# A fused two-layer model on one Trainium2 core: a third score bank and moved pieces in the attention, and the scan's scaling by beta on GpSimd

## The chip, the cores and the metric

The kernel runs as one program on one core of a Trainium2 chip. The metric is the device time of one execution in microseconds (us), from its start to its end; lower is better. The core has TensorE (PE, with its weight loads shown apart as PEld), VectorE (DVE), ScalarE (ACT), GpSimd (POOL) and SyncE (SP, whose queue starts most transfers).

## The reference

Two adaptive-norm layers run one after the other on x of 2048 rows by 512. Layer 0 is a causal attention with 16 heads of 32 and then a mixture of experts; layer 1 is a delta-rule scan with 16 heads of 128 and then a ternary product. The change touches the attention of layer 0 and the scan of layer 1:

```python
# layer 0, attention
scores = jnp.einsum('bhqd,bhkd->bhqk', q, k) / math.sqrt(D)
scores = jnp.where(causal, scores, -jnp.inf)
attn = jax.nn.softmax(scores, axis=-1)
op = jnp.einsum('bhqk,bhkd->bhqd', attn, v)
# layer 1, scan over time
S = S * jnp.exp(gt)[..., :, None]
u = (vt - jnp.einsum('bhk,bhkv->bhv', kt, S)) * bt[..., None]
S = S + kt[..., None] * u[..., None, :]
ot = jnp.einsum('bhk,bhkv->bhv', qt, S)
```

## The kernel before

The phases run one after the other, with a barrier between them: the projection, the attention (L438), its output and the router, the experts, the shared expert, the inputs and projections of the scan, the scan (L1822) and the ternary product. Every engine has its own written list of work; semaphores join them.

**Attention.** A pair of heads is loaded at a time (two sets of buffers, b = 0 and 1), and its 2048 queries are taken in four groups g of 512. A group of a pair is a unit i; four turns of a loop take eight units each. A slot i runs four stages of different units at once: the plain scores of unit i with their maxima on VectorE (`s` and `m`), the maxima turned to rows (`mt`, for unit i-1), the turned scores, their exp and the values product of unit i-2 (`t`, `pv`), and the output of unit i-3 (`ev`, `ot`). The plain scores cost g+1 chunks for each of 8 blocks, so a slot has the scores of group g and the values of group g-2. `s` writes one of two PSUM banks psS (L632), which VectorE's reduce (L724) frees; `t` (L654, L655) writes one of two banks psT, which ScalarE's exp (L695) frees; `pv` (L668) collects in psO, which ScalarE copies to oS (`ev`, L700). `mt` multiplies the maxima's three bfloat16 parts by the identity into bank psM (L641), and ScalarE copies the result, widened, into q1 (L688), where the turned scores of a later slot use it. `ot` turns oS into bank psX (L674) and VectorE divides (L745, L748). GpSimd cuts the later keys (L612). All eight PSUM banks are in use. `slot` writes the order by hand: `ev` and `ot` of unit i-3, then `mt` of unit i-1, then the scores and values, which `merged` spreads over the slot by their lengths (`LENGTH`). The first score product of a pair waits for all 14 loads of that pair (q0, k0: eight; q1, k1: four; values: two; `LOADS`), and everything on TensorE waits first for `s_made`, the rows of k1 that VectorE makes (L718).

**Scan.** 16 chunks of 128 rows by four groups j of four heads are 64 steps m. A step runs four stages of different m: `a_*` (prepare m), `s_*` (invert the 16 x 16 blocks of m-1 on GpSimd), `b_*` (join these to the whole inverse, m-2) and `c_*` (use, m-3). `AT` gives each piece its place in a step, and each engine does its pieces in that order. In `a_level` TensorE multiplies kpq by kx (L2020), VectorE decays kpq (L2253) and kx (L2257) for the next level and keeps the first four levels in nm (L2268); ScalarE keeps the last three (L2131). VectorE makes kpq at the start of a step (`a_start`, L2236). `a_end` on VectorE (place 0.82, L2275) scales the first half of nm by beta; `a_out` on SyncE (L1967) then stores it to nb_scr and loads its diagonal blocks to blk (L1972), and GpSimd's `s_block` (L2199 to L2209) inverts them; `s_back` returns the result, which `b_y` uses a step later. GpSimd's other work of a step is `a_start` (zero nm, L2186; q times k, L2190) at -0.04 and `c_r` (decay of the state, L2214) at 0.16. `a_diag` on TensorE (L2009) uses q times k. Every fourth step `c_out` on VectorE (0.815, L2337 and L2339) adds the output product (L2106) to x.

## Time and profile before

| | us |
|---|---|
| median of 3 runs | 5112.23 (5111.98 to 5116.05) |
| profiled execution | 5117.66 |
| its span, first to last instruction | 5115.9 |
| TensorE busy | 4515.3 (88%) |
| VectorE busy | 3046.0 (60%) |
| ScalarE busy | 1885.8 (37%) |
| GpSimd busy | 1471.0 (29%) |
| mean granted TensorE clock | 0.954 of full |

A row of a timeline has the start and the duration in us, the engine, the line in the kernel, the operation, what it writes and reads, and in brackets how long the engine was idle before it and what ended that. A row of waits has who waited for whom, the sum in us, how often, and the longest. TensorE's end times are modelled, with the pipeline's tail in them, so it can be short of its pace while it counts as busy. The weight loads run ahead of the products, so their waits start earlier.

### The profile page before, as it was taken

What the parts mean: (1) busy time and instruction counts of PE and PEld (TensorE: products, weight loads), DVE (VectorE), ACT (ScalarE), POOL (GpSimd) and SP (SyncE); (2) the same over time, 40 slices, a digit from 0 to 9 for tenths busy, and PEclk for the clock granted to TensorE, in tenths of its full rate; (3) what the DMA queues carried; (4) which work ended last, traced back from release to release, by engine and by line L of the source; (5) the groups of instructions that cost most, each with busy time, mean ns of one, the idle gap of its engine ahead of it and who ended that gap; (6) DMA issues with size and microseconds to landing.
All of it is one profiled execution on the core that took longest, in us unless ns stands there. A gap on an engine that the chain in (4) does not pass through costs nothing. (4 is left out here: it accounts for less than half of the span.)

```text
span 5115.9 us, 72563 instructions
## 1 busy us (share of the span) xinstructions
PE 4515.3 (88%) x20895; PEld 2683.9 (52%) x20963; DVE 3046.0 (60%) x5332; ACT 1885.8 (37%) x3553; POOL 1471.0 (29%) x2934
## 2 busy tenths in 40 slices
PE   8958888887689899988999997799999999999987
PEld 4522222232456444443444443677777777777773
DVE  4454444452411111237999998678777777778765
ACT  2223444443223200027888887122222222222222
POOL 0000000000211000004444444355545545545540
PEclk9879999999899999989999998699999999999998
DMA  4261313132422300003433434322323322323321
GB/s 173 74 167 30 96 30 96 30 112 80 147 81 66 132 25 25 17 5 96 116 115 112 119 115 119 114 79 80 84 75 81 86 76 80 85 75 80 86 56 50
DMA packets 728931, 429.92 MB, mean 84 GB/s; under 512 B 171633, under 2 KB 677105, under 8 KB 727217
## 3 DMA queue, kind: packets, MB, share of 16 engines
q1 hardware_dynamic: 562112, 322.04, 21.9%
q10 hardware_dynamic: 158400, 78.66, 5.4%
q0 software_dynamic: 8240, 27.01, 1.6%
q8 instruction: 92, 1.51, 0.1%
q14 instruction: 87, 0.70, 0.0%
HBM read 241.21 MB, written 186.38 MB: 84 GB/s over the span
## 5 line engine op out<-in xcount | busy, mean ns | idle before, releaser
L724 DVE TENSOR_REDUCE a_mx<-a_psS 128x1 f32<-128x512 f32 (+3 forms) x640 | 366.4, 607 | 404.3 <-PE a_psS L634 245.1
L1791 DVE SCALAR_TENSOR_TENSOR p_acc<-p_pre,p_cw,p_acc 128x512 f32<-128x512 f32 x576 | 559.5, 971 | 41.2 <-DVE p_acc L1789 1.4
L2020 PE MATMUL d_psL<-d_kpq,d_kx 128*128 128x128 f32 x3072 | 446.7, 290 | 76.6 <-DVE d_kx L2257 75.9
L2020 PEld LDWEIGHTS d_psL<-d_kpq,d_kx 128*128 128x128 f32 x3072 | 386.7, 197 | 114.8 <-issue 80.5
L695 ACT ACTIVATE a_pT<-a_psT 128x512 f32<-128x512 f32 (+3 forms) x640 | 321.3, 530 | 299.4 <-PE a_psT L655 294.0
L2253 DVE TENSOR_TENSOR d_kpq<-d_kpq,d_tot 128x512 f32<-128x512 f32 x384 | 274.9, 716 | 107.5 <-PE d_psL L2020 106.9
L612 POOL TENSOR_SCALAR_AFFINE_SELECT a_pT<-a_pT 128x128 f32<-128x128 f32 x256 | 73.5, 292 | 859.8 <-ACT a_pT L695 859.0
L2205 POOL TENSOR_TENSOR d_inv<-d_inv,d_tmp 32x14 f32<-32x14 f32 (+6 forms) x896 | 293.7, 328 | 70.2
L632 PE MATMUL a_psS<-a_k,a_q 128*128 128x512 bf16 (+3 forms) x607 | 211.8, 364 | 101.0 <-DVE a_mx L724 57.9
L2203 POOL TENSOR_TENSOR d_tmp<-d_inv,d_blk 32x14 f32<-32x14 f32 (+6 forms) x896 | 276.7, 309 | 70.1
L2131 ACT ACTIVATE d_nm<-d_psL 16x128 f32<-16x128 f32 (+2 forms) x448 | 153.4, 342 | 338.8 <-PE d_psL L2020 335.8
L668 PE MATMUL a_psO<-a_pT,a_vx 128*64 128x512 f32 (+3 forms) x1280 | 267.0, 540 | 0.0
L1371 DVE TENSOR_TENSOR x_at<-x_psU,x_sg 128x512 f32<-128x512 f32 x44 | 30.4, 691 | 380.0 <-PE x_psU L1320 380.0
L2268 DVE COPY_PREDICATED d_nm<-d_mT,d_psL 128x512 f32<-128x512 uint8 x256 | 253.8, 992 | 0.0
L654 PE MATMUL a_psT<-a_q,a_k 128*128 128x512 bf16 (+3 forms) x605 | 216.1, 358 | 39.9 <-ACT a_pT L695 34.4
L2106 PE MATMUL d_psY<-d_wo,d_yo 128*128 128x512 f32 x512 | 238.6, 609 | 3.4 <-DVE d_yo L2331 2.9
L2038 PE MATMUL d_psB<-d_Tm,d_nm 128*128 128x64 f32 x1536 | 205.0, 277 | 36.5 <-ACT d_TT L2145 31.8
L1654 PE MATMUL p_psk<-hk,p_w 128*128 128x512 f32 x512 | 231.7, 595 | 0.0
L655 PE MATMUL a_psT<-a_q,a_k 96*128 96x512 bf16 (+3 forms) x640 | 226.7, 355 | 4.5 <-issue 2.1
L1654 PE MATMUL p_psv<-hk,p_w 128*128 128x512 f32 x512 | 230.2, 592 | 0.0
L1654 PE MATMUL p_psq<-hk,p_w 128*128 128x512 f32 x512 | 230.2, 592 | 0.0
L2038 PEld LDWEIGHTS d_psB<-d_Tm,d_nm 128*128 128x128 f32 x1536 | 189.1, 194 | 47.0 <-issue 42.9
(327 smaller groups left out, 9005.0 us busy)
## 6 DMA issues: line engine op xcount, KB each, us to landing
kda_scr<-p_ob SPq DMA_DIRECT2D x320, 256.0 KB, 2.6
d_X<-kda_scr ACTq DMA_DIRECT2D x300, 256.0 KB, 3.9
xs_scr<-a_zeros SPq DMA_DIRECT2D x17, 2048.0 KB, 17.3
nb_scr<-d_nm SPq DMA_DIRECT2D x64, 256.0 KB, 2.3
d_Tm<-tm_scr SPq DMA_DIRECT2D x64, 256.0 KB, 3.0
d_TB<-tb_scr SPq DMA_DIRECT2D x64, 256.0 KB, 3.3
qk_scr<-q_parts SPq DMA_DIRECT2D x8, 1536.0 KB, 6.9
a_q<-qk_scr SPq DMA_DIRECT2D x48, 256.0 KB, 4.8
```

The costliest lines, as they stand in the source:

```text
L668: pe.matmul(psO[i % 2][64 * j:64 * j + 64, D - w:D], vx[:, b, kb, j, :], pT[:, n % NP, 0:w], start=(kb == 0), stop=(kb == KEYS(i) - 1)).th ...
L695: act.activation(pT[:, n % NP, 0:w], psT[j][:, 0:w], ACT.Exp, scale=SC).then_inc(s_ex.sem, 1)
L724: dve.tensor_reduce(mx[:, i % 2, j * 4 + qb, c:c + 1], psS[n % 2][:, 0:keys(i, qb, c)], AX, ALU.max).then_inc(s_mx.sem, 1)
L1654: ins = pe.matmul(psQ[t][:, :], w[:, b, IDX[t], k, :], K.hk[:, k, cols], start=(k == 0), stop=(k == KC - 1))
L1791: ins = dve.scalar_tensor_tensor(acc[:, j0, :], src, cw[:, j0, bass.ds(h, 1), j], acc[:, j0, :], ALU.mult, ALU.add)
L2020: ins = pe.matmul(psL[(l + 1) % 2][:, h, :], (kx[:, h, :] if l else X[:, j, 0, h, :]), rhs, start=True, stop=True)
L2038: ins = pe.matmul(psB[0][:, h, 0:HP], nm[:, j, h, 0, :], first(Tm[:, j % 2, h, :], i), start=True, stop=True)
L2106: ins = pe.matmul(flat, yo[:, h, :], wo[:, j * G + h, :], start=(j == 0 and h == 0), stop=(j == NQ - 1 and h == G - 1))
L2203: cp.done(pool.tensor_tensor(part, bc(inv[:, 0:n, n], 2, shape), bc(blk[:, n, n + 1:], 1, shape), ALU.mult))
L2205: ins = pool.tensor_tensor(inv[:, 0:n, n + 1:], inv[:, 0:n, n + 1:], part, ALU.subtract)
L2253: dve.tensor_tensor(view, view, bc(bc(old[:, :, 0], 1, [P, 2, G * n]), 3, [P, 2, G * n, s]), ALU.mult).then_inc(s_kp.sem, 1)
L2268: dve.copy_predicated(out, msk, dat).then_inc(s_Lc.sem, 1)
```

## The change

In the attention: psM gives up its own bank and shares psX; the freed bank is a third psS, and score products, reduces and their semaphores go round three. `mt` and `ot` leave the head of the slot: `merged` now places `mt` at one sixth and `ot` at five sixths of it (`rest_of_slot` and `most_of_slot` are empty items that only set the place). As the bank is shared, `mt` waits for VectorE's division of unit i-3, and `ot` for ScalarE's copy of the maxima of unit i+2. The loads of a pair are counted on two semaphores: eight (q0, k0) for the first score product, six (q1, k1, values) for the first turned score.

In the scan: `a_end`'s scaling by beta moves from VectorE to GpSimd, at the same place 0.82, between the inversion of m-1 and the next step's zeroing. It waits for ScalarE's last level copy.

```diff
--- before.py
+++ after.py
@@ -489,13 +489,16 @@
         rinv = sb("rinv", [P, 4, 2])
         zeros = sb("zeros", [P, D])
         ps = lambda n: ctx.enter_context(nc.psum_tensor("a_ps" + n, [P, D], F32))
-        psS = [ps("S0"), ps("S1")]
+        psS = [ps("S0"), ps("S1"), ps("S2")]
+        NS = len(psS)
         psT = [ps("T0"), ps("T1")]
         psO = [ps("O0"), ps("O1")]
-        psM, psX = ps("M"), ps("X")
+        psX = ps("X")
+        psM = psX
         sem = lambda n: Signal(ctx, nc, "a_" + n).sem
         s_const, s_made, s_zero = sem("constants"), sem("constants_made"), sem("zeros_made")
         s_in = [sem(f"pair_loaded{i}") for i in range(2)]
+        s_late = [sem(f"rests_and_values_loaded{i}") for i in range(2)]
         s_S, s_mx = Count(sem("scores"), lambda i: 8 * chunks(i)), Count(sem("score_max"), lambda i: 8 * chunks(i), 2)
         one = lambda i: 1
         s_mp, s_mt, s_mr = Count(sem("max_parts"), one), Count(sem("max_turned"), one, 2), Count(sem("max_rows"), one, 1)
@@ -516,7 +519,7 @@
                     out += [("pv", kb - 2)]
             return out + [("pv", KEYS(i) - 2)]
 
-        LENGTH = {"pv": 12, "t": 2}
+        LENGTH = {"pv": 12, "t": 2, "rest_of_slot": 2, "most_of_slot": 2}
 
         def merged(parts):
             out = []
@@ -529,8 +532,9 @@
 
 
             def slot(it, i, stages=(0, 1, 2, 3)):
-                todo = [(i - 3, "ev"), (i - 3, "ot")] * (3 in stages) + [(i - 1, "mt")] * (1 in stages)
-                todo += merged([(i, scores(i))] * (0 in stages) + [(i - 2, values(i - 2))] * (2 in stages))
+                todo = [(i - 3, "ev")] * (3 in stages)
+                todo += merged([(i, scores(i))] * (0 in stages) + [(i - 2, values(i - 2))] * (2 in stages)
+                               + [(i - 1, [("mt",), ("rest_of_slot",)])] * (1 in stages) + [(i - 3, [("most_of_slot",), ("ot",)])] * (3 in stages))
                 turn = it
                 if not isinstance(it, int):
                     reg = eng.alloc_register(f"a_turn{i}")
@@ -562,7 +566,8 @@
 
         place = lambda i: ((i // NG) % 2, i % NG)
         block = ctx.block(nc)
-        LOADS = 14 * 16
+        LOADS = 8 * 16
+        LATE = 6 * 16
 
         @block.sync
         def _(sp):
@@ -576,9 +581,9 @@
                         sp.wait_ge(s_made, 1)
                     for i, part in enumerate(parts):
                         heads = A["qk_scr"][part, bass.ds(h * D0 + at, 2 * D0), :].rearrange("(j d) t -> d j t", d=D0)
-                        sp.dma_start(to[(row + i) * D0:(row + i + 1) * D0, b, :, :], heads).then_inc(s_in[b], 16)
+                        sp.dma_start(to[(row + i) * D0:(row + i + 1) * D0, b, :, :], heads).then_inc((s_in if row == 0 else s_late)[b], 16)
                 for j in range(2):
-                    sp.dma_start(vx[:, b, :, j, 0:D0], A["v_scr"].rearrange("(n p) c -> p n c", p=P)[:, :, bass.ds((h + j) * D0, D0)]).then_inc(s_in[b], 16)
+                    sp.dma_start(vx[:, b, :, j, 0:D0], A["v_scr"].rearrange("(n p) c -> p n c", p=P)[:, :, bass.ds((h + j) * D0, D0)]).then_inc(s_late[b], 16)
 
             def clear(i):
                 rows = A["xs_scr"].rearrange("(i n p) d -> i p n d", n=CLEAR, p=P)
@@ -625,10 +630,14 @@
                 w = keys(i, qb, c)
                 if n == 0 and g == 0:
                     pe.wait_ge(s_in[b], (it + i // PER) * LOADS + LOADS)
-                pe.wait_ge(s_mx.sem, s_mx.of(it, i, n - 2))
+                if n >= NS:
+                    pe.wait_ge(s_mx.sem, s_mx.of(it, i, n - NS))
+                elif not (isinstance(it, int) and it == 0 and i == 0):
+                    total = 8 * chunks(i - 1)
+                    pe.wait_ge(s_mx.sem, s_mx.of(it, i - 1, total - 1 - (total - 1 - n) % NS))
                 q = (4 * g + qb) * P
                 last = c == chunks(i) - 1
-                to = psS[n % 2]
+                to = psS[n % NS]
                 ins = pe.matmul(to[:, 0:w], q0[:, b, j, q:q + P], k0[:, b, j, c * D:c * D + w], start=True, stop=not last)
                 if last:
                     ins = pe.matmul(to[:, w - P:w], mask[:, :], idb[:, :], start=False, stop=True)
@@ -637,6 +646,8 @@
             def mt(it, i):
                 pe.wait_ge(s_mp.sem, s_mp.of(it, i))
                 pe.wait_ge(s_mr.sem, s_mr.of(it, i - 1))
+                if not (isinstance(it, int) and it == 0 and i < 3):
+                    pe.wait_ge(s_o.sem, s_o.of(it, i - 3))
                 for qb in range(4):
                     ins = pe.matmul(psM[0:6, qb * P:(qb + 1) * P], mp[:, i % 2, qb, :, :].rearrange("p e j -> p (e j)"), idb[:, :], start=True, stop=True)
                 ins.then_inc(s_mt.sem, 1)
@@ -647,6 +658,8 @@
                 w = width(i, kb)
                 if n == 0:
                     pe.wait_ge(s_mr.sem, s_mr.of(it, i))
+                    if g == 0:
+                        pe.wait_ge(s_late[b], (it + i // PER) * LATE + LATE)
                 pe.wait_ge(s_ex.sem, s_ex.of(it, i, n - 2))
                 qs = slice(g * D + D - w, g * D + D)
                 ks = slice(kb * P, (kb + 1) * P)
@@ -670,6 +683,8 @@
             def ot(it, i):
                 pe.wait_ge(s_ev.sem, s_ev.of(it, i))
                 pe.wait_ge(s_o.sem, s_o.of(it, i - 1))
+                if not (isinstance(it, int) and it == TURNS - 1 and i + 2 >= PER):
+                    pe.wait_ge(s_mr.sem, s_mr.of(it, i + 2))
                 for qb in range(4):
                     ins = pe.transpose(psX[:, qb * P:(qb + 1) * P], oS[:, i % 2, qb * P:(qb + 1) * P], K.ident[:, :])
                 ins.then_inc(s_ot.sem, 1)
@@ -721,7 +736,7 @@
             def s(it, i, j, qb, c):
                 n = (j * 4 + qb) * chunks(i) + c
                 dve.wait_ge(s_S.sem, s_S.of(it, i, n))
-                dve.tensor_reduce(mx[:, i % 2, j * 4 + qb, c:c + 1], psS[n % 2][:, 0:keys(i, qb, c)], AX, ALU.max).then_inc(s_mx.sem, 1)
+                dve.tensor_reduce(mx[:, i % 2, j * 4 + qb, c:c + 1], psS[n % NS][:, 0:keys(i, qb, c)], AX, ALU.max).then_inc(s_mx.sem, 1)
 
             def m_(it, i):
                 dve.wait_ge(s_mx.sem, s_mx.of(it, i, 8 * chunks(i) - 1))
@@ -1954,6 +1969,9 @@
 
         block = ctx.block(nc)
 
+        def beta_of(c, j):
+            return bc(K.beta[:, c, j * G:(j + 1) * G], 2, [P, G, P])
+
         @block.sync
         def _(sp):
             sp.dma_start(mraw.rearrange("p (l n) -> p l n", l=NL), A["const_level"]).then_inc(const.sem, 16)
@@ -2174,7 +2192,7 @@
 
         @block.gpsimd
         def _(pool):
-            for s in (s_zero, s_Sd, s_qk):
+            for s in (s_zero, s_Sd, s_qk, s_nm):
                 s.start(pool)
             cp.done(pool.memset(eye[:, :, :], 0.0))
             cp.settle(pool)
@@ -2188,6 +2206,10 @@
                 if not (isinstance(m, int) and m == 0):
                     pool.wait_ge(s_L.sem, s_L.of(m * (NL + 1) - (NL + 1)))
                 pool.tensor_tensor(qk[:, :, :], X[:, j, 0, :, :], X[:, j, 1, :, :], ALU.mult).then_inc(s_qk.sem, 1)
+
+            def a_end(m, c, j):
+                after(pool, K.idle, s_Lc.sem, s_Lc.of(m * (NL + 1) + NL))
+                pool.tensor_tensor(nm[:, j, :, 0, :], nm[:, j, :, 0, :], beta_of(c, j), ALU.mult).then_inc(s_nm.sem, 1)
 
             def s_block(m, c, j, n):
                 if n == 1:
@@ -2213,11 +2235,11 @@
                 after(pool, K.idle, s_S.sem, s_S.of(m - 1))
                 pool.tensor_tensor(Sd[:, :, :], St[:, j * G:(j + 1) * G, :], bc(tot_end[:, j, :], 2, [P, G, P]), ALU.mult).then_inc(s_Sd.sem, 1)
 
-            steps(pool, {f.__name__: f for f in (a_start, s_block, c_r)}, [cp])
+            steps(pool, {f.__name__: f for f in (a_start, a_end, s_block, c_r)}, [cp])
 
         @block.vector
         def _(dve):
-            for s in [s_Lc, s_kp, s_kx, s_nm, s_Yc, s_T, s_R, s_U, s_sum, s_og, s_y, s_x]:
+            for s in [s_Lc, s_kp, s_kx, s_Yc, s_T, s_R, s_U, s_sum, s_og, s_y, s_x]:
                 s.start(dve)
             dve.wait_ge(const.sem, 32)
             dve.memset(TB0[:, :, :, :], 0.0).then_inc(s_iz.sem, 1)
@@ -2267,13 +2289,6 @@
                 dat = psL[(l + 1) % 2][:, :, :].rearrange("p g (e n s) -> p (g e) n s", e=2, s=s)
                 dve.copy_predicated(out, msk, dat).then_inc(s_Lc.sem, 1)
 
-            def beta_of(c, j):
-                return bc(K.beta[:, c, j * G:(j + 1) * G], 2, [P, G, P])
-
-            def a_end(m, c, j):
-                dve.wait_ge(s_Lc.sem, s_Lc.of(m * (NL + 1) + NL))
-                dve.tensor_tensor(nm[:, j, :, 0, :], nm[:, j, :, 0, :], beta_of(c, j), ALU.mult).then_inc(s_nm.sem, 1)
-
             def b_y(m, c, j, i):
                 dve.wait_ge(s_Y.sem, s_Y.of(m * NB + i))
                 dve.wait_ge(s_Z.sem, s_Z.of(m * NB + i - 1))
@@ -2338,7 +2353,7 @@
                 cd.settle(dve)
                 dve.tensor_tensor(K.x[:, c, :], K.x[:, c, :], yx[:, :], ALU.add).then_inc(s_x.sem, 1)
 
-            steps(dve, {f.__name__: f for f in (a_start, a_diag, a_level, a_end, b_y, b_z, c_r, c_u, c_s, c_sum, c_norm, c_out)}, [cd])
+            steps(dve, {f.__name__: f for f in (a_start, a_diag, a_level, b_y, b_z, c_r, c_u, c_s, c_sum, c_norm, c_out)}, [cd])
 
 
 def phase_ternary(nc, A, K):
```

## Rows read from the trace of the kernel before

**Rows 1.** Busy time by stage: attention, then scan (us, busy per engine, clock, DMA, GB/s).
```profile
331.00:1246.00 915.00, 760.12 (x3644) 262.38 (x3712) 413.56 (x864) 370.31 (x704) 73.52 (x256) 0.97 0.25 68
3188.00:5010.00 1822.00, 1634.49 (x11384) 1371.81 (x11384) 1390.11 (x2596) 484.31 (x1024) 888.18 (x2114) 0.96 0.30 81
```

**Rows 2.** Tile psM: duration ns min/median/max, first and last start.
```profile
L688 ACT ACTIVATE a_q<-a_psM x32: 1012/1012/1012, 338.3 to 1187.8; 6x1024 bf16<-6x1024 f32 x32
```

**Rows 3.** Busy time of a group-2 and a group-3 slot of the attention.
```profile
691.50:709.60 18.10, 13.08 (x72) 5.20 (x73) 14.96 (x32) 4.93 (x10) 2.29 (x8) 1.00 1.00 201
709.60:738.20 28.60, 22.67 (x110) 8.09 (x112) 20.46 (x40) 9.57 (x18) 2.29 (x8) 1.00 0.01 2
```

**Rows 4.** Waits in the attention: who for whom, us in total, times, longest.
```profile
PEld a_psS L632 <- DVE a_mx L724: 147.4, 277, 1.3
...
PE a_psS L632 <- DVE a_mx L724: 57.9, 150, 1.0
...
PE a_psT L654 <- ACT a_pT L695: 34.4, 117, 0.6
...
PE a_psM L641 <- DVE a_mp L739: 18.7, 16, 1.9
PE a_psX L674 <- ACT a_oS L700: 17.2, 24, 0.9
```

**Rows 5.** Waits in that group-3 slot, 709.6 to 738.2 us.
```profile
PEld a_psS L632 <- DVE a_mx L724: 8.6, 15, 1.1
```

**Rows 6.** Waits in the scan, 3500 to 4500 us.
```profile
POOL d_inv L2199 <- DMA d_blk<-nb_scr: 208.6, 37, 8.3
...
DVE d_TT L2296 <- PE d_psB L2050: 58.9, 27, 2.2
...
PE d_psL L2020 <- DVE d_kx L2257: 33.8, 66, 0.6
...
PE d_psL L2020 <- DVE d_kpq L2236: 4.6, 10, 0.5
```

**Rows 7.** Timeline at the start of the attention.
```profile
319.28 2.27 DVE L718 CAST a_k<-a_pick 32x4096 bf16<-32x4096 f32 x1
...
331.36 0.26 PE L632 MATMUL a_psS<-a_k,a_q 128*128 128x128 bf16 x1 [38.08 <-DMA a_vx<-v_scr]
```

**Rows 8.** Busy time of a stretch ahead of the first score product.
```profile
320.00:322.00 2.00, 0.00 (x0) 0.00 (x0) 1.55 (x1) 0.00 (x0) 0.00 (x0) 0.50 0.00 0
```

**Rows 9.** Tile nm: the scaling by beta on VectorE, min/median/max.
```profile
L2275 DVE TENSOR_TENSOR d_nm<-d_nm,k_beta x64: 681/1420/1428, 3221.8 to 4951.6; 128x512 f32<-128x512 f32 x64
```

**Rows 10.** Timeline of TensorE in two scan steps.
```profile
3539.72 1.17 PE L2020 MATMUL d_psL<-d_kpq,d_kx 128*128 128x128 f32 x8 [0.50 <-DVE d_kx L2257]
...
3557.12 3.70 PE L2106 MATMUL d_psY<-d_wo,d_yo 128*128 128x512 f32 x8
...
3562.12 1.05 PE L2009 MATMUL d_psL<-d_one,d_qk 128*128 128x1 f32 x8 [0.26 <-ACT d_kxT L2137]
```

**Rows 11.** Timeline of GpSimd in the same steps.
```profile
3537.86 0.72 POOL L2199 TENSOR_TENSOR d_inv<-d_eye,d_blk 32x256 f32<-32x256 f32 x1 [4.51 <-DMA d_blk<-nb_scr]
...
3557.70 1.49 POOL L2190 TENSOR_TENSOR d_qk<-d_X 128x512 f32<-128x512 f32 x1
```

**Rows 12.** Tile Sd: the state's decay on GpSimd, min/median/max.
```profile
L2214 POOL TENSOR_TENSOR d_Sd<-d_St,d_tot_end x64: 1028/1482/1488, 3272.3 to 4990.8; 128x512 f32<-128x512 f32 x64
```

**Rows 13.** Timeline of ScalarE: the last level copy.
```profile
3555.84 0.58 ACT L2131 ACTIVATE d_nm<-d_psL 64x512 f32<-64x512 f32 x1
```

**Rows 14.** Timeline of SyncE's queue: the store of the scaled matrix.
```profile
3559.84 0.36 SPq L1967 DMA_DIRECT2D nb_scr<-d_nm  x1
```

**Rows 15.** Timeline of VectorE beside 3537.86.
```profile
3537.93 1.22 DVE L2253 TENSOR_TENSOR d_kpq<-d_kpq,d_X 128x512 f32<-128x512 f32 x1 [0.41 <-PE d_psL L2020]
```

**Rows 16.** Groups by line in the scan, 3500 to 4500 us.
```profile
L2253 DVE TENSOR_TENSOR d_kpq<-d_kpq,d_tot 128x512 f32<-128x512 f32 x218 | 155.2, 712 | 53.5 <-PE d_psL L2020 53.2
...
L2236 DVE TENSOR_TENSOR d_kpq<-d_X 128x1024 f32<-128x1024 f32 x37 | 44.9, 1213 | 2.4 <-issue 2.4
```

## What the change does to the time: a prediction

> **What bounds the kernel now.** I read the stage table first. The attention runs from 331 to 1246 us and the scan from 3188 to 5010 us; the change touches nothing else. In both TensorE is the busiest engine, 760 of 915 us and 1634 of 1822 us, with VectorE next at 414 and 1390 us [rows 1]. So an edit pays only where TensorE stands still, or where VectorE or ScalarE makes it.
>
> In the attention, slots begin with the four products of the row maxima into psM, which ScalarE copies out 32 times, from 338.3 to 1187.8 us [rows 2]. Those products' starts bound the slots and give four kinds of slot, by the query group whose scores are taken; two of them matter here, group 2 with 18.1 us and group 3 with 28.6 [rows 3]. VectorE is busy 15.0 of 18.1 us in a group-2 slot and 20.5 of 28.6 in a group-3 slot. The first is near VectorE's own pace, the second is at nobody's: both engines wait for each other. The waits of the stage say where TensorE stands: 57.9 us before a score product for a reduce to free one of two score banks (147.4 us on the weight-load side, which also counts time in which the product before still ran), 18.7 us before the maxima's products for VectorE's parts, 17.2 us before the output's transposes for ScalarE's copy, and 34.4 us for an exp to free a turned bank [rows 4]. In that same group-3 slot the weight loads wait 8.6 us for reduces [rows 5], while VectorE is idle for 28.6 - 20.5 = 8.1 us.
>
> In the scan a step is about 27 us, 64 steps in all. Its waits over 1000 us (37 steps) show TensorE idle 33.8 us for kx and 4.6 us for kpq, while VectorE's last inverse step waits 58.9 us for TensorE [rows 6]. So VectorE's stream is not the bound; TensorE's is, with a few half-microsecond holes that VectorE makes.
>
> **Attention, the start.** Today the first score product waits for all 14 loads. It starts at 331.36 us and its wait ends with the values' load [rows 7]. The q0 and k0 loads are issued first and have landed by 320 us: from 320 to 322 the DMA engines move nothing [rows 8]. The other condition, the made k1 rows, is met when VectorE's second CAST ends, at 319.28 + 2.27 = 321.55 us [rows 7]. With the loads split the product starts at about 321.6: 9.7 us gained. The late loads are needed two slots on; the first two slots take about 20 us from the first product, so what landed at 331.3 is there by then.
>
> **Attention, the head of a slot.** Today TensorE waits at each head for ScalarE's copy of the output (17.2 us in 24 heads, 0.7 each), transposes, and then multiplies the maxima [rows 4]. Moved into the slot, at one sixth (maxima) and five sixths (transposes), both find their inputs old. Removed: 17.2 + 18.7 = 35.9 us [rows 4]. Given back: ScalarE's widening copy of the maxima (1.01 us [rows 2]) now falls between two exps instead of at the head, and the exp behind it is late by up to 0.6 us in the slots where no values product hides it (groups 1 and 3, 16 slots: up to 10 us). What waits behind the two moved pieces on TensorE is the next turned or plain score product. Their new waits, for the shared bank psX to be read by VectorE and by ScalarE, are for work most of a slot older: nothing. Value taken 25 us, bounds 15 (most of the maxima's wait only turns into a wait for VectorE) and 36.
>
> **Attention, the third score bank.** Score products come in clusters around the long values product; with two banks VectorE drains them and idles while TensorE does values. A group-3 slot cannot be shorter than VectorE's 20.5 us plus some 1.6 us of small gaps in its chain of maxima, 22.1; taking the 8.6 us of weight-load waits out of 28.6 gives TensorE 20.0 [rows 3, 5]. Hitting neither bound exactly, I take 25.1, so 3.5 us in each of eight slots, 28 us. Group-2 slots are at VectorE's pace and give some 3 us together; groups 0 and 1 show no such wait of note. Value 31 us. Bounds 0 (the exps' two banks take the time over, already 34.4 us of waits) and 57.9, all that TensorE waits for reduces [rows 4]. What is late next is that exp round trip, untouched here. Sum of the attention: 9.7 + 25 + 31 = 66 us, bounds 25 and 104.
>
> **Scan, what leaves VectorE.** The scaling takes 1.42 us in most steps and 0.68 in others, the shortest [rows 9]. Behind it VectorE's next instruction waits for TensorE's last inverse product, 58.9 us in 27 of 37 steps or 2.2 each [rows 6]; that product stands behind the 3.70 us output product [rows 10]. So in three of four steps taking it off VectorE shortens nothing: it was hidden behind the output product. In the fourth, where VectorE also adds the output to x, the scaling is on the path: decayed kpq comes late and TensorE waits, 4.6 us in 10 steps, 0.46 each [rows 6]. I take 0.3 us in each of 16 such steps, 5 us; bounds 0 and 0.46 times 16, 7.
>
> **Scan, what GpSimd gains.** The trace of before has no such scaling on GpSimd. The nearest rows are its own products of this shape: 1.49 us for qk, and for the state's decay, with a broadcast operand as the scaling has, 1.03 us at least and 1.48 in the middle [rows 11, 12]. I take 1.3, bounds 1.03 and 1.5. The input is ready when ScalarE's last level copy ends, 3555.84 + 0.58 = 3556.42 [rows 13]; GpSimd is free by then: qk at 3557.70 stands behind only the zeroing, and the inversion of the step was over before [rows 11]. So it runs 3556.5 to about 3557.9, and queued behind it are the zeroing, qk (3557.70 now) and the decay [rows 11]: each about 0.8 us later. qk then ends near 3560.0, and TensorE takes it at 3562.12 [rows 10]; the decay is used a step later. Both are covered, by 2 us. SyncE's store of the scaled matrix goes out at about 3558.0 instead of 3559.84 [rows 14], 1.8 us earlier, its four loads with it, and the inversion on GpSimd starts that much earlier (3563.4 for 3565.22). In the fourth kind of step it is 4.8 us earlier. The inversion's result has slack: GpSimd waits 208.6 us in 37 steps for those loads [rows 6].
>
> Where the inversion's first instruction lands matters. Now it begins at 3537.86 beside VectorE's kpq product, which takes 1.22 us [rows 15] where the group's mean is 0.71 [rows 16], and TensorE waits 0.50 us for the kx behind it [rows 10, 11]. Moved 1.8 us ahead it meets, in most steps, VectorE work that reads PSUM instead. I take 0.45 us gained in two of three normal steps (32 of them), 14 us, and none where it meets the product that makes kpq. Less 1 us for small overlaps, the scan gives 5 + 14 - 1 = 18 us. Bounds: 0.46 x 16 + 0.50 x 48 = 31 us gained; 0.55 x 64 = 35 us lost, if VectorE's product that makes kpq, which TensorE needs at once, is stretched by as much as that 0.5 us.
>
> On collisions: the row shows an all-SBUF VectorE product doubled to 1.42 us where GpSimd's qk lies beside it and 0.68 us where nothing does [rows 9]. The Trainium skill, GPSIMD Engine Reference, Specifications, says the two engines share their SBUF interfaces and contend where a VectorE instruction has two SBUF inputs; by that rule, the trace agrees. The same page (Performance versus the Vector engine) has an elementwise product 1.96 times slower on GpSimd, which speaks against the move: from 0.68 us an estimate of 1.33 us, and the sum would stay as it is, since GpSimd has the room.
>
> **Rivals.** (1) The third bank gives nothing: exps and TensorE's order hold group-3 slots. Attention 9.7 + 25, scan as above: 53 us gained, about 5060; with the scan at nothing 5078. For it: 34.4 us of exp waits. Against: in group-3 slots the reduces' waits are far larger than the exps'. (2) The attention gives all its waits, 104, and the scan 18: 122 gained, 4990; with the scan at its bound 4977. For it: 147.4 us of weight-load waits leave room. Against: group-2 slots are at VectorE's pace. (3) The shared bank psX binds: TensorE waits about 1 us a slot for VectorE to read the output before maxima may be written. 32 us of the 66 go, 5060. Against: VectorE reads the output a sixth of a slot or more ahead of need. (4) Slower: GpSimd and VectorE stretch each other in the scan. The scaling now lies beside the last kpq and kx products and the inversion's start beside the product that makes kpq, on TensorE's path. It takes 1.21 us [rows 16]; stretched by 1.42 / 0.68 [rows 9] it costs 1.3 us more a step, 83 us over 64; the attention's 66 go and 17 us remain, 5128. It decides from 66 / 64 = 1.03 us a step. Against: the 1.22 us row shows only 0.5 us for a collision, and the inversion's first instruction took but 0.72 us [rows 11, 15].
>
> **How the numbers follow.** The profiled execution took 5117.66 us, its span 5115.9 and 1.8 us around it. 5117.7 - 66 - 18 = 5033.7. The median of the runs, 5112.23, is 5.4 below the profiled one, so 5028. Chances: forecast 0.63, rival (1) 0.17, (2) 0.11, (3) 0.06, (4) 0.03. The range 4985 to 5075 leaves out the ends of (2) and (1) and all of (4). This kernel's runs lie within 0.1% of each other and 0.2% (10 us) is about what a measurement can tell from no change. Faster by more 0.96, within 0.01, slower 0.03.
>
> **What would show it.** After: the first score product at about 321.6 us; no wait of TensorE for ScalarE's output copy or for the maxima's parts; group-3 slots near 25 us, group 2 near 17; the exps' waits grown; the attention some 57 us shorter from its first product, besides the earlier start. In the scan: the scaling on GpSimd at 1.0 to 1.5 us, the store issued about 1.8 us earlier against the output product, VectorE's wait for the last inverse product longer by about 1 us, TensorE's 33.8 us for kx in 37 steps down to some 20, and the scan near 1804 us. The forecast is wrong if group-3 slots stay above 27 us, or if TensorE waits for kpq in every step.

## The result, and the profile after

The changed kernel takes 4990.96 us (median of 4 runs, 4983.25 to 4996.11) against 5114.14 us before (4 runs): the ratio is 0.9756, 95% interval 0.9739 to 0.9773, so it is 123 us or 2.4% faster. Forecast were 5028 us and a gain of 84. The time lies in the stated range, 6 us above its lower end, and almost on the number of rival (2), 4990.

The page of the changed kernel, its first lines:

```profile
span 4992.7 us, 72698 instructions
...
PE 4479.3 (90%) x20896; PEld 2669.1 (53%) x20963; DVE 3057.7 (61%) x5268; ACT 1883.0 (38%) x3553; POOL 1510.5 (30%) x2998
...
PEclk9889999999799999979999998799999999999998
```

The span is 4992.7 us for 5115.9. VectorE lost 64 instructions and is busy 3057.7 us where it was 3046.0: a first sign that the scaling's time did not simply leave it. In the scan alone its busy time rose from 1390.1 us [rows 1] to 1414.8, as the next rows show.

Busy time of the two stages after, as in [rows 1] (the attention from its first score product, then the scan):

```profile
321.60:1142.00 820.40, 730.16 (x3645) 260.82 (x3712) 400.22 (x865) 368.26 (x704) 73.79 (x256) 0.99 0.29 78
3089.00:4886.00 1797.00, 1622.96 (x11384) 1357.05 (x11384) 1414.80 (x2532) 483.41 (x1024) 927.71 (x2178) 0.97 0.31 82
```

The attention lasts from 321.7 to 1141.4 us and had lasted from 331.4 to 1245.7: 914 us became 820, and it starts 9.7 us earlier, so its end came 104 us earlier. TensorE is now busy 730 of 820 us, 89%, for 83%. Its mean granted clock rose from 0.97 to 0.99 of full: it runs at 2.4 GHz in nearly all of the stage, and fewer stretches stand at 1.2. The scan's time from the first to the last product that makes kpq fell from 1732.6 to 1712.6 us, and its end came another 5 us closer to its start, 25 us in all. The other 6 us of the span's balance were lost between the two stages, where nothing changed; a run with the same attention (x4 below) did not lose them.

The start of the attention after, as in [rows 7]:

```profile
319.35 2.27 DVE L733 CAST a_k<-a_pick 32x4096 bf16<-32x4096 f32 x1
...
321.68 0.29 PE L641 MATMUL a_psS<-a_k,a_q 128*128 128x128 bf16 x1 [28.26 <-DVE a_k L733]
```

The first score product waits for the CAST of the k1 rows alone. The slots, group 2 and then group 3, as in [rows 3] (bounded here by the first reduce of a unit, since the maxima's products no longer stand at the head; with those bounds the same two slots of the kernel before lasted 18.2 and 30.1 us, and VectorE was busy 15.0 and 20.4 us in them):

```profile
643.70:659.70 16.00, 13.99 (x79) 5.62 (x78) 14.43 (x33) 6.54 (x13) 2.26 (x8) 1.00 1.02 213
659.70:683.60 23.90, 20.77 (x109) 8.04 (x111) 19.52 (x41) 9.36 (x18) 2.34 (x8) 1.00 0.08 13
```

The group-3 slot went from 30.1 to 23.9 us, VectorE busy 19.5 of it; group 2 from 18.2 to 16.0 with VectorE busy 14.4. Groups 1 and 0, from the same starts: 36.4 to 35.6 and 25.8 to 24.3 us. Two of the eight group-2 slots are longer in either kernel, 24.5 and 24.2 us before and 20.3 and 20.6 after: TensorE stands for some 4.6 us there before and 6.3 after, released by nothing that the profile shows, and its clock is then at 1.2 GHz for 6.8 us. The waits of the stage, as in [rows 4]:

```profile
PEld a_psS L641 <- DVE a_mx L739: 111.0, 232, 1.5
...
PE a_psT L667 <- ACT a_pT L710: 33.8, 120, 0.4
...
PE a_psS L641 <- DVE a_mx L739: 26.4, 71, 1.2
...
PE a_psX L689 <- ACT a_oS L715: 0.7, 1, 0.7
...
PE a_psX L652 <- DVE a_mp L754: 0.5, 1, 0.5
```

TensorE's wait for reduces fell from 57.9 to 26.4 us, for the output's copy from 17.2 to 0.7 and for the maxima's parts from 18.7 to 0.5. The wait for exps is unchanged, 33.8 for 34.4. (Some score products are missing from the traces of before and after; x1 and x4 below have them all, and their waits for reduces are 54.0 and 23.3 us.)

In the scan, TensorE's waits over 1000 us (37 steps), as in [rows 6]:

```profile
POOL d_inv L2221 <- DMA d_blk<-nb_scr: 91.0, 37, 2.6
...
DVE d_TT L2311 <- PE d_psB L2068: 48.4, 27, 1.9
...
PE d_psL L2038 <- DVE d_kx L2279: 25.2, 37, 0.9
```

The waits for kx fell from 66 to 37 times and from 33.8 to 25.2 us, and the wait for kpq has left the list (4.6 us before). Over all 64 steps the waits for kx fell from 75.4 to 57.1 us and those for kpq from 6.5 to 0.2, together 25 us, as much as the scan is shorter. GpSimd waits 91.0 us for its blocks instead of 208.6. The scaling itself, and ScalarE's copy ahead of it, in one step:

```profile
L2212 POOL TENSOR_TENSOR d_nm<-d_nm,k_beta x64: 1038/1040/1122, 3123.2 to 4830.0; 128x512 f32<-128x512 f32 x64
```

```profile
3450.75 0.58 ACT L2149 ACTIVATE d_nm<-d_psL 64x512 f32<-64x512 f32 x1
```

It takes 1.04 us on GpSimd. The step around it, GpSimd, then VectorE, then TensorE and SyncE's queue:

```profile
3451.59 1.04 POOL L2212 TENSOR_TENSOR d_nm<-d_nm,k_beta 128x512 f32<-128x512 f32 x1 [7.15 <-ACT d_nm L2149]
...
3453.05 1.32 POOL L2208 TENSOR_TENSOR d_qk<-d_X 128x512 f32<-128x512 f32 x1
...
3457.98 0.96 POOL L2221 TENSOR_TENSOR d_inv<-d_eye,d_blk 32x256 f32<-32x256 f32 x1 [2.43 <-DMA d_blk<-nb_scr]
```

```profile
3451.89 0.76 DVE L2274 TENSOR_TENSOR d_tot_end<-d_tot 128x4 f32<-128x4 f32 x1
3452.57 0.68 DVE L2275 TENSOR_TENSOR d_kpq<-d_kpq,d_tot 128x512 f32<-128x512 f32 x1
3453.17 1.48 DVE L2279 TENSOR_TENSOR d_kx<-d_kx,d_tot 128x256 f32<-128x256 f32 x1
...
3457.15 1.21 DVE L2258 TENSOR_TENSOR d_kpq<-d_X 128x1024 f32<-128x1024 f32 x1
...
3460.03 0.69 DVE L2275 TENSOR_TENSOR d_kpq<-d_kpq,d_X 128x512 f32<-128x512 f32 x1 [0.46 <-PE d_psL L2038]
3460.64 0.47 DVE L2279 TENSOR_TENSOR d_kx<-d_kx,d_X 128x256 f32<-128x256 f32 x1
```

```profile
3452.03 3.70 PE L2124 MATMUL d_psY<-d_wo,d_yo 128*128 128x512 f32 x8
3455.56 0.60 PE L2045 MATMUL d_psL<-k_ident,d_kx 128*128 128x128 f32 x4
...
3457.03 1.05 PE L2027 MATMUL d_psL<-d_one,d_qk 128*128 128x1 f32 x8 [0.26 <-ACT d_kxT L2155]
...
3461.34 1.17 PE L2038 MATMUL d_psL<-d_kpq,d_kx 128*128 128x128 f32 x8
```

```profile
3452.73 0.36 SPq L1985 DMA_DIRECT2D nb_scr<-d_nm  x1
```

The store goes out 0.7 us behind the start of the output product (3452.03); it had been 2.7 us behind it [rows 10, 14]. The inversion's first instruction (3457.98) now begins under the product that makes kpq, which keeps its 1.21 us; the kpq and kx products that follow are at 0.69 and 0.47 us, and TensorE's next product with kx (3461.34) waits for nothing. The price is beside GpSimd's scaling, zeroing and qk: VectorE's last kx product takes 1.48 us, and the tiny product before it (4 numbers a partition) 0.76 us. In the step of [rows 10] these two took 0.41 and 0.15 us, and it was the scaling on VectorE that lay beside qk, with 1.42 us.

### The profile page after: what moved, and what is told of

Read it like the earlier page. It is cut to its first block and busy times, and to the rows that moved or that the text cites. A ratio compares the mean times of both kernels' runs of the same rounds, so it can differ in the third digit from the quotient of the medians.

```text
span 4992.7 us, 72698 instructions
## 1 busy us (share of the span) xinstructions
PE 4479.3 (90%) x20896; PEld 2669.1 (53%) x20963; DVE 3057.7 (61%) x5268; ACT 1883.0 (38%) x3553; POOL 1510.5 (30%) x2998
## 5 line engine op out<-in xcount | busy, mean ns | idle before, releaser
L710 ACT ACTIVATE a_pT<-a_psT 128x512 f32<-128x512 f32 (+3 forms) x640 | 321.7, 530 | 279.7 <-PE a_psT L668 270.7
L667 PE MATMUL a_psT<-a_q,a_k 128*128 128x512 bf16 (+3 forms) x614 | 216.8, 354 | 39.3 <-ACT a_pT L710 33.8
L641 PE MATMUL a_psS<-a_k,a_q 128*128 128x512 bf16 (+3 forms) x599 | 194.6, 356 | 56.8 <-DVE a_k L733 28.3
L2056 PE MATMUL d_psB<-d_Tm,d_nm 128*128 128x64 f32 x1536 | 203.5, 276 | 36.9 <-ACT d_TT L2163 35.5
L2279 DVE TENSOR_TENSOR d_kx<-d_kx,d_tot 128x256 f32<-128x256 f32 x384 | 235.8, 614 | 0.0
```

Source lines behind the costliest of these rows:

```text
L710: act.activation(pT[:, n % NP, 0:w], psT[j][:, 0:w], ACT.Exp, scale=SC).then_inc(s_ex.sem, 1)
L2279: dve.tensor_tensor(early, early, bc(old[:, :, 1], 2, [P, G * n, s]), ALU.mult).then_inc(s_kx.sem, 1)
```

## The experiments

Each is an edit of the kernel before or after, with `...` where lines of it are left out; ratios are to the kernel before.

**x1, the loads alone.** The kernel before, with

```diff
-        LOADS = 14 * 16
+        LOADS = 8 * 16
+        LATE = 6 * 16
-  ... .then_inc(s_in[b], 16)
+  ... .then_inc((s_in if row == 0 else s_late)[b], 16)
+                    if g == 0:
+                        pe.wait_ge(s_late[b], (it + i // PER) * LATE + LATE)
```

> The kernel before with one part of the change: the loads of a pair counted on two semaphores. Everything else, the scan too, is the kernel before. All theories: the first score product at 321.6 us instead of 331.4 and 9.7 us less in all, about 5104 us; no later wait goes, since later pairs are loaded many slots ahead. If the values were needed soon, the first turned score would wait for them and part of the 9.7 us would come back.

Measured 5105.9 us, ratio 0.9985 (0.9975 to 0.9994): 3 to 13 us, and the forecast 9.7 lies within. All slots are as long as before. In its trace the first score product starts at 324.56 us, 6.8 us earlier than in the kernel before, as the CAST that releases it ends 2.9 us later than there; in the eleven traces with the split loads besides the changed kernel that start lies between 318.5 and 325.2 us.

**x2, the moved pieces with two score banks.** x1, and

```diff
-                todo = [(i - 3, "ev"), (i - 3, "ot")] * (3 in stages) + [(i - 1, "mt")] * (1 in stages)
+                todo = [(i - 3, "ev")] * (3 in stages)
+  ... merged([... (i - 1, [("mt",), ("rest_of_slot",)]) ... (i - 3, [("most_of_slot",), ("ot",)]) ...])
```

> The kernel before with the split loads and with the maxima's products at one sixth and the output's transposes at five sixths of a slot, still two score banks and a bank of its own for the maxima; scan as before. The attention gained 104 us where 66 were forecast, 9.7 of them from the loads. Theory A (the third bank was sized too small): placement gives the forecast 25 us, so about 5079 us. Theory B (placement was sized too small, since the head's waits also stop VectorE and ScalarE): about 60 us, so 5044 us. Theory C (the two only work together): under 15 us, above 5089 us.

Measured 5067.5 us, ratio 0.9910 (0.9893 to 0.9926): 38 us less than x1, between theories A and B and nearer to A. Placement was worth 1.5 times its forecast. TensorE's waits in x1 (first line) and in x2:

```profile
PE a_psS L634 <- DVE a_mx L728: 54.0, 154, 0.6
```

```profile
PE a_psS L640 <- DVE a_mx L738: 65.3, 155, 1.2
...
PE a_psT L666 <- ACT a_pT L709: 31.9, 113, 0.4
```

The head's 36.0 us of waits in x1 are 0.7 here, but the waits for reduces grew by 11.3. Those for exps fell by 2.7. So the waits fell by 27 us; TensorE's busy time fell by 12.5 us more, from 770.0 to 757.5 for the same 3712 instructions.

**x3, the third bank with both pieces at the head, on the shared bank.** The changed attention with

```diff
-                todo = [(i - 3, "ev")] * (3 in stages)
-  ... merged([... (i - 1, [("mt",), ("rest_of_slot",)]) ... (i - 3, [("most_of_slot",), ("ot",)]) ...])
+                todo = [(i - 3, "ev")] * (3 in stages) + [(i - 1, "mt")] * (1 in stages) + [(i - 3, "ot")] * (3 in stages)
+  ...
```

> The kernel before with the split loads and the third score bank on the shared maxima and output bank, the maxima's products and the output's transposes both at the head of the slot (the maxima first, as the shared bank wants it); scan as before. Theory A: the bank gives about 65 us, so 5039 us. Theory B: the forecast 31 us, so 5073 us. Theory C: under 20 us, above 5084 us. The head has one more wait here, the output's transposes for ScalarE's 1.0 us copy of the maxima, at most 32 us together.

Measured 5109.7 us, ratio 0.9996 (0.9986 to 1.0005): nothing gained, even the loads' part gone. Its waits:

```profile
PE a_psX L651 <- DVE a_mp L753: 43.9, 23, 2.6
...
PE a_psX L688 <- ACT a_q L702: 35.5, 30, 1.4
...
PE a_psS L640 <- DVE a_mx L738: 18.3, 78, 0.5
```

The third bank does its work (18.3 us of waits for reduces where x1 has 54.0), but the shared bank puts 35.5 us of waits for ScalarE's copy of the maxima on TensorE's path, and the maxima, now first in the slot, wait 43.9 us for VectorE. TensorE also ran slower: in the attention its granted clock is 0.95 of full for 0.97 in x1, which is 99 us at 1.2 GHz for 47, and it is busy 778.7 us for 770.0. Whether the stops at the head bring the clock down was not tested. The run mixes these causes and decides nothing on the bank; x5 takes the bank apart from them.

**x5, the third bank at the head with banks of their own.** x3 with the head in its old order, and

```diff
-        psX = ps("X")
-        psM = psX
-        psO = [ps("O0"), ps("O1")]
+        psM, psX = ps("M"), ps("X")
+        psO = [ps("O0")]
-                    pe.wait_ge(s_ev.sem, s_ev.of(it, i - 2))
+                    pe.wait_ge(s_ev.sem, s_ev.of(it, i - 1))
...
```

The two waits that came with the shared bank are gone too.

> The kernel before with the split loads, three score banks and the head of the slot as before (output's transposes, then the maxima's products, each into a bank of its own); the bank comes from the values' two banks made one, whose next user waits for ScalarE's copy at the head. Scan as before. So far: loads alone 5106 us, moved pieces with two banks 5067, all of the attention 5014, three banks with both pieces at the head on one shared bank 5110, with 35.5 us of TensorE's waits for ScalarE's copy of the maxima. Theory S (that wait spoiled the run, the bank works at the head too): 35 to 50 us less than 5106, so 5056 to 5071 us. Theory T (the bank pays only when the head's waits are gone, since at the head both engines stop together): under 15 us, above 5091 us.

Measured 5052.8 us, ratio 0.9887 (0.9872 to 0.9902): 53 us less than x1, 3 more than theory S had at most. Theory S holds: the bank pays without the moved pieces. With both pieces at the head, the third score bank gives 53 us where the maxima and the output have banks of their own (x5) and nothing where they share one (x3). From the starts of the units, a typical group-2 slot fell from 18.2 to 16.2 us and a typical group-3 slot from 30.2 to 26.8. TensorE shows no wait for the values' one bank.

**x4, the attention alone.** The changed attention, the scan as before.

> The kernel before with the whole change of the attention and the scan as before. All theories: 5114 - 104 = 5010 us, and the scan as long as in the kernel before. If the changed attention also moved the scan (where its code or its start lies), this would be off by the difference.

Measured 5013.7 us, ratio 0.9807 (0.9791 to 0.9824). Its scan is within 4 us as long as in the kernel before, 1728.4 us for 1732.6 between the first and the last product that makes kpq. From x1: placement 38 and bank 53 are 91 us, and x4 is 92 us below x1. The two add up. The attention of x1 and of x4, from the first score product to the last division:

```profile
324.50:1237.10 912.60, 769.99 (x3712) 261.81 (x3712) 413.52 (x865) 370.30 (x704) 73.51 (x256) 0.97 0.26 70
```

```profile
321.70:1141.50 819.80, 743.09 (x3712) 260.61 (x3712) 400.40 (x864) 368.43 (x704) 74.20 (x256) 0.99 0.29 78
```

Of the 93 us between them 66 are idle time of TensorE (142.6 to 76.7), and 27 are busy time for the same 3712 instructions. The clock stands at 1.2 GHz for 47 us in x1 and 24 in x4, which explains at most 12 of these 27. The rest stays open; a product can count as busy while it is short of its pace.

**x6, the scan alone.** The attention as before, the changed scan.

> The kernel before with the scan's change alone: the scaling by beta on GpSimd; attention as before. If the parts add up: the scan 20 to 25 us shorter, so 5114 - 22 = 5092 us. If the scan's gain needed the phase that the attention left it in, nothing: 5114 us.

Measured 5089.2 us, ratio 0.9954 (0.9940 to 0.9967), 22 us less than its runs of before (5111.2). Attention alone and scan alone multiply to 0.9762; together they gave 0.9756. Within the intervals the parts are independent.

**x8, the scaling ahead of the sum, in every engine's order.** The changed attention and, in the scan before,

```diff
-            "a_start": -0.04, ... "a_end": 0.82, "a_out": 1.04,
+            "a_start": -0.04, ... "a_end": 0.812, "a_out": 1.04,
```

> The changed attention, the scaling on VectorE as before but at place 0.812, ahead of the addition of the output to x (0.815) in every fourth step; nothing moves in the other steps. The changed attention alone took 5013.7 us. The store goes out some 4 us earlier in every fourth step and VectorE's last 0.7 us are off the end of that step. Both theories: TensorE's 0.46 us wait for kpq goes in 16 steps, 7 us, so 5007 us. If the place behind the addition cost nothing: 5014 us.

Measured 5044.2 us, ratio 0.9871 (0.9856 to 0.9886): 30 us slower than x4, where 7 us of gain were expected. The expectation said that nothing moves in other steps, and that was wrong: `AT` holds for all engines, and TensorE's `a_end` (the transposes of kx) moved ahead of the output product too:

```profile
PE d_psL L2042 <- DVE d_kx L2272: 34.6, 36, 1.0
PE d_psL L2035 <- DVE d_kx L2272: 18.8, 36, 0.9
...
PE d_psL L2035 <- DVE d_kpq L2251: 6.2, 10, 0.6
```

The 34.6 us for kx ahead of L2042, the transposes, are new; they are what the 3.70 us product covers in the kernel before [rows 10]. They are near 1 us a step; as the wait for kx at the next product fell from 33.8 us [rows 6] to 18.8, losing the cover costs about half of that, the 30 us measured in 64 steps.

**x11, the same for VectorE alone.** The scaling on VectorE gets a name of its own in `AT` (`a_scale`, at 0.812), so that it can be placed alone; `a_end`, now TensorE's transposes only, is back at 0.82.

> The changed attention (5013.7 us), the scaling on VectorE but at place 0.812, ahead of the addition to x, on VectorE alone: the transposes of kx on TensorE stay behind the output product, where the run before with this aim had moved them too (5044 us, TensorE waiting 34.6 us for kx ahead of those transposes in 36 steps). Only every fourth step changes. Theory: the wait for kpq (0.46 us in 16 steps) goes and the store is 4 us earlier there, 5006 us. If the addition's place behind the output product keeps kpq late all the same: 5014 us.

Measured 5002.5 us, ratio 0.9786 (0.9773 to 0.9800), 11 us below x4. The wait for kpq is gone, and about half of the scan's gain is had without GpSimd, by order on VectorE alone. The waits for kx do not fall (37.4 us in 72 waits, for 33.8 in 66 before), so the other half is elsewhere.

**x9, VectorE gets its load back.** x7, which gave the second scaling a buffer of its own, has no time: such a buffer takes 2048 B a partition, and 1632 are free. x9 is the changed kernel, and on VectorE at 0.82, into a buffer that is there already

```diff
+            def a_end(m, c, j):
+                dve.wait_ge(s_Lc.sem, s_Lc.of(m * (NL + 1) + NL))
+                ...
+                cd.done(dve.tensor_tensor(yx[:, :].rearrange("p (g n) -> p g n", g=G), kpq[:, j, 0, :, :], beta_of(c, j), ALU.mult))
...
```

> The changed kernel (4991 us) with a second scaling of the same shape on VectorE at place 0.82, where the scaling stood: the k half of kpq by beta, into the buffer of the output's sum, with the waits that keep that buffer's own use apart. GpSimd's scaling and the early store stay; VectorE has its old load back. Theory timing (the scan's gain comes mostly from the earlier store, which moves the inversion's first instruction off the products that make kx): about 6 us lost, in the steps where VectorE adds to x, so 4997 us, and TensorE's waits for kx stay near 25 us in 37 steps. Theory relief (VectorE's shorter list gives the gain): 20 us or more lost, 5011 us.

Measured 5002.0 us, ratio 0.9786 (0.9772 to 0.9800), 11 us above the changed kernel, between the two theories and nearer to the timing theory.

```profile
PE d_psL L2038 <- DVE d_kx L2279: 25.4, 37, 0.9
...
PE d_psL L2038 <- DVE d_kpq L2258: 6.3, 9, 0.7
```

As the timing theory said, the waits for kx stay at 25.4 us; the loss is the wait for kpq, back at 6.3 us in 9 waits here and at 9.8 us over all 64 steps. The forecast of 6 us was low.

**x10, the late store.** The changed kernel, and in `a_out` on SyncE

```diff
+                if not (isinstance(m, int) and m < 2):
+                    after(sp, K.idle, s_Yc.sem, s_Yc.of((m - 2) * NB + NB - 1))
```

> The changed kernel with one wait more on SyncE: the store of the scaled matrix also waits until VectorE has made the last masked product Y of the step. That puts the store about 3.0 us behind the start of the output product; it was 2.7 before the change and 0.6 after. VectorE and GpSimd do what they do in the changed kernel. Theory timing: the inversion's first instruction meets the first kpq and kx products again, TensorE's waits for kx go back from 25 to near 34 us in 37 steps, 12 to 18 us lost, so about 5005 us. Theory relief: nothing lost, 4991 us.

Measured 5007.9 us, ratio 0.9798 (0.9785 to 0.9812), 17 us above the changed kernel.

```profile
PE d_psL L2040 <- DVE d_kx L2281: 34.1, 64, 0.6
```

```profile
L2281 DVE TENSOR_TENSOR d_kx<-d_kx,d_X 128x256 f32<-128x256 f32 x37 | 30.0, 810 | 0.0
```

The waits for kx are back at 34.1 us in 64 waits, and the first kx product of a step takes 810 ns on the mean. Over all 64 steps they are 14.5 us more than in the changed kernel. Only the time of the store changed: it goes out 3.1 us behind the start of the output product (median of the steps) for 0.8 in the changed kernel and 2.7 before. So this is the timing's share.

**x13, both.** x9 and x10 in one kernel.

> The changed kernel with both earlier edits: the second scaling on VectorE (alone it lost 11 us) and the late store (alone 17 us). The whole gain of the scan's change is 5013.7 - 4991 = 23 us. If timing and relief are all of it and partly the same microseconds: back to the changed attention alone, 5014 us. If they are separate, or the second scaling hurts beyond what the first did: 5019 us or more. If part of the gain has a third cause, it stays: below 5009 us.

Measured 5019.1 us against 5115.4 for its runs of before, ratio 0.9807 (0.9794 to 0.9821), the ratio of the attention alone. So the two causes are the scan's gain, and no third of more than some 10 us is left. By ratios x9 loses 0.30%, x10 0.42% and both 0.51%, 26 us. That is 11 us less than the sum of the two, but each ratio is known to 7 us only, so neither an overlap nor which cause is the larger is shown.

**x12, a third bank for the exps.** The changed kernel, and

```diff
-        psT = [ps("T0"), ps("T1")]
-        psO = [ps("O0"), ps("O1")]
+        psT = [ps("T0"), ps("T1"), ps("T2")]
+        psO = [ps("O0")]
-                pe.wait_ge(s_ex.sem, s_ex.of(it, i, n - 2))
+                if n >= 3:
+                    pe.wait_ge(s_ex.sem, s_ex.of(it, i, n - 3))
+                elif not (isinstance(it, int) and it == 0 and i == 0):
+                    total = 2 * KEYS(i - 1)
+                    pe.wait_ge(s_ex.sem, s_ex.of(it, i - 1, total - 1 - (total - 1 - n) % 3))
-                to = psT[j]
+                to = psT[n % 3]
...
```

The values' product and its waits go to the one bank psO as in x5.

> The changed kernel with a third bank for the turned scores as well; it comes from the values' product, whose two banks become one, the next unit's first values product waiting for ScalarE's copy at the slot's start. This asks what is late next in the attention: TensorE still waits 33.8 us for exps to free a turned bank (147 us on the weight-load side). Theory (the exp round trip is next): 30 to 60 us less, so 4930 to 4960 us, with a group-1 slot going from 35.6 to about 32. Rival (order on TensorE and ScalarE's pace hold it): under 10 us, above 4981 us.

Measured 4929.8 us, ratio 0.9642 (0.9629 to 0.9655), 61 us less than the changed kernel: the fastest of all. Its waits for exps:

```profile
PEld a_psT L671 <- ACT a_pT L714: 39.1, 114, 0.6
...
PE a_psT L671 <- ACT a_pT L714: 1.3, 6, 0.2
```

The weight loads' waits for exps fell from 147.0 to 39.1 us, TensorE's own from 33.8 to 1.3. Group-1 slots went from 35.6 to 31.6 us and group-0 slots from 24.3 to 21.1. The table gathers the attention, by the starts of its units (us; a typical slot of each group, away from the first units and from those with a lower clock; the last column from the first reduce to the last division):

| kernel | group 0 | group 1 | group 2 | group 3 | stage |
|---|---|---|---|---|---|
| before | 25.8 | 36.4 | 18.2 | 30.2 | 913.5 |
| x2, moved, two banks | 24.7 | 35.7 | 17.7 | 28.1 | 872.8 |
| x3, three banks, head, shared | 26.5 | 38.0 | 20.0 | 30.1 | 918.7 |
| x5, three banks, head, own | 25.8 | 36.4 | 16.2 | 26.8 | 862.7 |
| after (x4 the same) | 24.3 | 35.6 | 16.0 | 23.9 | 818.8 |
| x12 | 21.1 | 31.6 | 15.8 | 23.5 | 757.4 |

## Why the prediction was right or wrong

**Right in direction and range, low by a third of the gain.** 84 us were forecast and 123 measured. The forecast's own case was not the one that came: rival (2), all the attention's waits with the scan at 18, gave 4990 and had a chance of 0.11. The terms:

| term | forecast | measured | from |
|---|---|---|---|
| loads | 9.7 | 6 to 8; start 6.8 earlier in x1, 9.7 in the changed kernel | x1, traces |
| moved pieces | 25 (15 to 36) | 38 | x2 below x1 |
| third bank | 31 (0 to 58) | 53 | x5 below x1 |
| attention | 66 (25 to 104) | 98 to 104 | x4, trace |
| scan | 18 (-35 to 31) | 22 to 26 | x6, x13 |

**The loads.** Right in the mechanism: the product is released by the CAST, and no later wait for the values shows. That it starts at 321.68 us for a forecast 321.6 is in part luck, since x1 has it at 324.56.

**The head.** The two waits went as foretold, 35.9 us to 1.2. The step that failed is "Given back": the 10 us for ScalarE's copy of the maxima between two exps. TensorE's waits for exps did not grow with the pieces moved, 31.9 us in x2 for 34.6 in x1 and 33.8 in the changed kernel. What was given back is another wait, which the forecast had only in its lower bound: that for VectorE's reduces, 11.3 us more in x2 than in x1. So the waits gave 27 us, near the value of 25 and for another reason. The other 11 of the 38 us are a term that the forecast did not have: TensorE is busy 12.5 us less for the same instructions. Its stretches at 1.2 GHz fell from 47 to 37 us, which is at most 5 us of that; the rest stays open.

**The third bank.** The group-3 slots were sized rightly: they give 3.3 us from the bank in the mean (x1 to x5) for a forecast 3.5, and a typical one 4.2 with the pieces moved (x2 to after). The step that failed is "Group-2 slots are at VectorE's pace and give some 3 us together": the first gave 1.1 us, five gave 1.9 to 2.8 and the two with the lower clock 3.6 and 3.9, 20 us in all. VectorE was busy 15.0 of 18.1 us there [rows 3], and I called 3.1 us of idle time its pace. The bank removed two thirds of them, and the slot now stands at 16.0 us with VectorE busy 14.4. By units, x1 to x5, group 3 gave 25 us, group 2 gave 20, and the first two units 4 (13.3 to 10.3 us for the second one, which has scores and hardly anything else): 49 us of the 53. "What is late next is that exp round trip" was right, and x12 shows it: 61 us.

**The shared bank.** Rival (3) did not come: 1.2 us of waits on it in the changed kernel. x3 shows when it would have.

**The scan.** The two causes were the right ones, their size low by 4 to 8 us. The late store brings the waits for kx back (x10), and the addition to x had kpq late (x9, x11). How the earlier store helps was foretold wrongly. The forecast counted a gain where the inversion's first instruction would meet VectorE work that reads PSUM, and none where it meets the product that makes kpq. It meets that product in 58 of 64 steps, and the gain came all the same: it begins behind that product, so that it is held itself, and VectorE's next instruction (L2263) reads PSUM and is not. The row that the forecast started from [rows 15] was a rare one as well: the first kpq product of a step is stretched in 7 of the 64 steps before, the first kx product in 32, and neither in any step after. So the 14 us of that term, for 18 measured in the waits for kx, were near by luck. The waits for kx were to fall to some 20 us in 37 steps and fell to 25.2; in number from 66 to 37. The scaling took 1.04 us, the lower bound, for a value of 1.3. The prediction's 1.96 from the Trainium skill, GPSIMD Engine Reference, Performance versus the Vector engine, is a ratio for an addition; this product took 1.53 times its 0.68 us [rows 9]. One sign was forecast wrongly: VectorE was to wait 1 us longer a step for TensorE's last inverse product, and it waits less, 48.4 us for 58.9. What left its list came back as stretch: its last kx product takes 1.48 us beside qk, and the tiny product ahead 0.76. The output product covers both, as the forecast's cover of 3.70 us said. The term of kpq in the fourth step was sized at 5 us from TensorE's waits alone; x9 and x11 put 11 us on it, and the waits for kpq over all 64 steps were 6.5 us.

**Rival (4), slower.** The collision it lives on costs VectorE next to nothing: the product that makes kpq keeps its 1.21 to 1.23 us in 61 of 64 steps, and GpSimd's instruction is held instead (the last section has the rows). The Trainium skill, GPSIMD Engine Reference, Specifications, has contention where a VectorE instruction reads two SBUF inputs; the runs agree that such pairs collide and show which side pays.

## What to carry to other kernels

- Where two engines hand buffers back and forth, ask for each slot what share of the bounding engine's time is idle before calling it bound. 3 us of 18 were idle, and a third buffer took two of them; one more for the next round trip gave 61 us.
- A buffer freed by sharing is only free where its users are far apart in the order. The third score bank was worth 53 us with own banks, nothing with the users side by side, and 54 us with them a sixth and five sixths into the slot.
- Moving work off an engine acts through what it lets start earlier as much as through the time it frees. Here undoing the earlier store cost 17 us and undoing the shorter list 11, too close to be told apart, and a change of order on VectorE alone had half the gain.

## What was not expected of the hardware

- VectorE became busier (3046.0 to 3057.7 us) with 64 instructions fewer of 0.7 to 1.4 us each: products of 0.15 and 0.41 us stretch to 0.76 and 1.48 us while GpSimd works on 512 numbers a partition. GpSimd's own qk in turn fell from 1.49 to 1.32 us.
- Which side pays goes by who began first. In another step of the changed kernel GpSimd begins behind VectorE (VectorE's row, then GpSimd's):

```profile
3430.70 1.23 DVE L2258 TENSOR_TENSOR d_kpq<-d_X 128x1024 f32<-128x1024 f32 x1 [0.26 <-issue]
```

```profile
3431.20 1.31 POOL L2221 TENSOR_TENSOR d_inv<-d_eye,d_blk 32x256 f32<-32x256 f32 x1 [2.50 <-DMA d_blk<-nb_scr]
```

GpSimd's instruction takes 0.72 us alone. Here it begins 0.50 us into the 1.23 us product, overlaps it for 0.7 and takes 1.31, 0.6 more. In the step shown above it begins 0.83 us in, overlaps for 0.4 and takes 0.96, 0.2 more; VectorE's product has its 1.21 to 1.23 us both times. In the kernel before GpSimd began first, by 0.07 us: it kept its 0.72 and VectorE's product took 1.22 us, 0.5 more [rows 11, 15]. So the later one is held for about as long as the first still runs. Half of the steps of the kernel before show it twice over (GpSimd's row, then VectorE's):

```profile
3565.22 1.17 POOL L2199 TENSOR_TENSOR d_inv<-d_eye,d_blk 32x256 f32<-32x256 f32 x1 [4.58 <-DMA d_blk<-nb_scr]
```

```profile
3565.12 0.69 DVE L2253 TENSOR_TENSOR d_kpq<-d_kpq,d_X 128x512 f32<-128x512 f32 x1 [0.45 <-PE d_psL L2020]
3565.73 0.95 DVE L2257 TENSOR_TENSOR d_kx<-d_kx,d_X 128x256 f32<-128x256 f32 x1
```

GpSimd's instruction begins 0.10 us into the kpq product and takes 1.17; the kx product behind begins while it still runs and takes 0.95 us for 0.42. That kx is the one TensorE waits for, and the earlier store takes this collision away. In 35 steps of the kernel before, 53 of the changed kernel and 46 of x10 GpSimd's instruction begins with more than 0.13 us left of such a VectorE product, and in each of them it takes 0.72 us and what was left, less 0.12 to 0.15. That is read from rows; no run was made for it alone.
